# A transformer block on one core: x loaded first, k in chunks on GpSimd's queue, the last head's projection two steps later, tables loaded in idle time

### Which function is being tuned?

```python
ada = silu(c) @ Wada + bada                       # c: one row of 512 per batch
shift1, scale1, gate1, shift2, scale2, gate2 = split(ada, 6)
h = ln(x) * (1 + scale1) + shift1                 # x: (2, 2048, 512) float32
q, k, v = h @ Wq + bq, h @ Wk + bk, h @ Wv + bv   # 16 heads of 32
A = softmax(q k^T / sqrt(32))
x = x + gate1 * ((A v) @ Wo + bo)
h2 = ln(x) * (1 + scale2) + shift2
out = x + gate2 * (gelu(h2 @ W1 + b1) @ W2 + b2)  # inner width 1024
```

### Which lines change?

Five things are done. (1) On the sync engine's queue, x's first chunk and three weight pieces are issued ahead of 18 semaphore increments, x ahead of the first modulation weights; ScalarE waits only for c ahead of its first activation, and for the other constants later. (2) ScalarE copies both first row results ahead of the first weight split, and makes the second split after the first chunk's modulation; VectorE makes its part in the same order, and takes the first modulation result ahead of the scaling of x. (3) On GpSimd's queue, k of heads 1 and 0 is loaded in four column chunks, each written to all four row groups by one DMA, instead of one whole copy per row group. Head 0's loads wait until 4 products of the last chunk are made, its low k until 6 are. The last w2 split stands between head 1's loads and head 0's. (4) The first projection's four tiles are laid after steps 9 to 12 of the last head instead of 7 to 10; the reciprocals of the second unit are loaded in two halves with the attention rows between; the copy of a sum moves behind two blocks of the modulation. (5) ScalarE runs one small activation each for Exp and Gelu ahead of their first real use.

```diff
-STEPS_SPLIT, STEP_PROJECT, STEP_TRANSPOSE = (2, 6), 7, 15
+STEPS_SPLIT, STEP_PROJECT, STEP_TRANSPOSE = (2, 6), 9, 15
...
         @block.sync
-            for s in start_at_one:
-                sp.sem_inc(s, START)
...
-            load_ada(0)
             load_x_mixed(0, *ORDER[0])
+            load_ada(0)
             load_ada(1)
             load_w(0)
+            for s in start_at_one:
+                sp.sem_inc(s, START)
             load_w(1)
             load_w(2)
...
-            def load_rec(b, c, dst):
-                for k in range(KC):
+            def load_rec(b, c, dst, parts=range(KC)):
+                for k in parts:
...
-            load_rec(*UNITS[1], [rec1[:, k, :] for k in range(KC)])
+            load_rec(*UNITS[1], [rec1[:, k, :] for k in range(KC)], (0, 1))
             sp.wait_ge(pv_mm, START + G * NT)
             load_oT(*UNITS[1])
+            load_rec(*UNITS[1], [rec1[:, k, :] for k in range(KC)], (2, 3))
...
         @block.gpsimd
+            def load_k_by_chunk(dst, src, g, done):
+                for c in range(NQ):
+                    at = slice(c * CH, (c + 1) * CH)
+                    rows = src[1][g * DH:(g + 1) * DH, at].rearrange("(o d) q -> o d q", o=1).broadcast_to((NQ, DH, CH))
+                    pool.dma_start(dst[:, at].bitcast(F32), rows).then_inc(done, 16)
+
             split_w2(3)
             pool.wait_ge(a_max, FILLS)
-            load_hi(pool, 1, 1, hi1_in)
-            pool.wait_ge(qkv_mm, (NCHUNK - 1) * MM_CHUNK)
-            load_hi(pool, 0, 0, hi0_in)
-            load_k(pool, k_lo[0], qk_lo, 0, lo0_in)
+            load_q(pool, q_hi[1], qk_hi, 1, hi1_in)
+            load_k_by_chunk(k_hi[1], qk_hi, 1, hi1_in)
             split_w2(4)
+            pool.wait_ge(qkv_mm, (NCHUNK - 1) * MM_CHUNK + QUADS_AT[0])
+            load_q(pool, q_hi[0], qk_hi, 0, hi0_in)
+            load_k_by_chunk(k_hi[0], qk_hi, 0, hi0_in)
+            pool.wait_ge(qkv_mm, (NCHUNK - 1) * MM_CHUNK + QUADS_AT[1])
+            load_k_by_chunk(k_lo[0], qk_lo, 0, lo0_in)
...
         @block.scalar
-            consts = ((c_sb[:], cT), (bada_sb[:], badaT), (bq_sb[:, 0, :], bqT), (bq_sb[:, 1, :], bkT), (b1_sb[:], b1T))
+            act.dma_start(c_sb[:], cT).then_inc(c_in, 16)
+            consts = ((bada_sb[:], badaT), (bq_sb[:, 0, :], bqT), (bq_sb[:, 1, :], bkT), (b1_sb[:], b1T))
...
-            act.wait_ge(consts_in, 16 * N_CONST)
+            act.wait_ge(c_in, 16)
...
+            def load_table(function):
+                nc.scalar.activation(table_out[:], minus_half[:, 0:1], function)
...
             take_rows(0)
+            take_rows(1)
             split_hi(0)
-            take_rows(1)
-            split_hi(1)
             act.wait_ge(mod_ok, 2)
             for blk in range(KC):
                 modulate1(0, 0, ORDER[0][0], blk)
+            split_hi(1)
             split_hi(2)
+            act.wait_ge(consts_in, 16 * N_CONST)
...
             chunk(NCHUNK - 1, 1, None)
+            act.wait_ge(ident_ok, 3)
+            load_table(ACT.Exp)
...
             probs(G - 1, between)
-            take_sums(USES_END[:1])
+            load_table(ACT.Gelu)
...
-            modulate3(0)
+            modulate3(0, (0, 1))
+            take_sums(USES_END[:1])
+            modulate3(0, (2, 3))
...
         @block.vector
-            norm1(0, 0)
+            x_stats(0, 0, 0, range(TT))
+            norm_mean(0, stats_ok, mv_ok)
             take_ada(0)
+            norm_apply(0, x1c[0], x1c[0], rstd_ok, xn_ok)
+            take_ada(1)
             split_lo(0)
-            take_ada(1)
-            split_lo(1)
             for blk in range(KC):
                 remainder(0, blk, hT_hi, hTf1, hT[0], hT_lo)
+            split_lo(1)
             split_lo(2)
             norm1(1, 1)
```

More of the change, by code:

```diff
@@ L241, in block_kernel @@
         rstd = sb("rstd", [P, TT])
+        table_out = sb("table_out", [P, 1])
         part_max = sb("part_max", [P, NT, NQ])
@@ L250, in block_kernel @@
         sel = tmp3[:, 1, P + B * P:P + B * P + COL]
+        c_in = sem("c_in")
         consts_in = sem("consts_in")
@@ L384, in block_kernel @@
         LATE_STEP = 11
-        N_CONST = 5
+        N_CONST = 4
         ORDER = [(b, c) for b in range(B) for c in range(CPB)]
@@ L442, in on_all_partitions @@
                 return r.rearrange("(o d) -> o d", o=1).broadcast_to((P, D))
+            load_x_mixed(0, *ORDER[0])
             load_ada(0)
-            load_x_mixed(0, *ORDER[0])
             load_ada(1)
             load_w(0)
+            for s in start_at_one:
+                sp.sem_inc(s, START)
             load_w(1)
@@ L921, in _, with modulate3 @@
             probs(G - 1, between)
-            take_sums(USES_END[:1])
-            def modulate3(n):
+            load_table(ACT.Gelu)
+            def modulate3(n, blocks=range(KC)):
                 b = UNITS[n][0]
                 act.wait_ge(m1_mm, START + n * FB)
-                for blk in range(KC):
+                for blk in blocks:
                     modulate(n, b, blk, h2_mm, h2_lo, hTf3, h2T, MOD_SHIFT2, MOD_SCALE2, h2_hi)
             act.wait_ge(pv_mm, START + (G - 1) * NT + NT - RING + SLOT_HTF3 + 1)
-            modulate3(0)
+            modulate3(0, (0, 1))
+            take_sums(USES_END[:1])
+            modulate3(0, (2, 3))
             act.wait_ge(w2_last_lo, 1)
```

### What does the profiler show before the change?

How to read it: one execution, slowest core, us unless ns; L and a number is a source line. 1 busy time by engine, 2 the same in 40 slices (tenths; PEclk the granted TensorE clock), 3 DMA queues, 4 the chain that set the end, 5 groups by cost and what they waited for, 6 DMA issues and landing times.

```text
span 2407.8 us, 48495 instructions
## 1 busy us (share of the span) xinstructions
PE 2355.9 (98%) x19312; PEld 1340.1 (56%) x19312; DVE 1743.4 (72%) x2866; ACT 1403.7 (58%) x2591; POOL 1672.5 (69%) x806
## 2 busy tenths in 40 slices
PE   6999989999999999999999999999999989999998
PEld 4788864444444444444444444444444458888887
DVE  4445747888888888888888888888888656656653
ACT  3232317777777777777777777777777642222221
POOL 0001029999999999999999999999999842233320
PEclk9999999999999999999999999999999989999999
DMA  8566452333323232322323232322323222222210
GB/s 278 186 206 202 134 169 70 75 73 69 82 62 86 61 86 60 79 60 60 78 62 77 57 81 56 83 56 65 74 63 72 68 85 80 70 70 70 71 36 35
DMA packets 208653, 211.14 MB, mean 88 GB/s; under 512 B 116253, under 2 KB 149021, under 8 KB 198889
## 3 DMA queue, kind: packets, MB, share of 16 engines
q1 hardware_dynamic: 204898, 200.91, 32.0%
q0 software_dynamic: 1248, 5.51, 0.9%
q10 hardware_dynamic: 2280, 1.63, 0.3%
HBM read 147.11 MB, written 60.59 MB: 86 GB/s over the span
## 4 chain that ended last, share of the span: by engine, by line
PE 93%; ACT 2%; DMA 2%; DVE 1%; issue 1%; SPq 0%; POOL 0%; ACTq 0%; POOLq 0%
PE ps L1411 21%; PE ps L1268 20%; PE ps L1387 11%; PE ps L1375 11%; PE ps L1518 7%; PE ps L1400 7%; PE ps L1389 6%; PE ps L1391 5%; PE ps L1396 3%; DMA q_lo<-work 1%; PE ps L1277 1%; ACT work L871 1%; PE ps L1308 1%; DVE acts_r L1146 0%; DVE stats L990 0%
## 5 line engine op out<-in xcount | busy, mean ns | idle before, releaser
L1106 DVE TENSOR_REDUCE part_max<-ps 128x1 f32<-128x512 f32 x1968 | 1222.2, 682 | 265.1 <-PE ps L1375 265.1
L893 ACT ACTIVATE work<-ps 128x512 f32<-128x512 f32 x2048 | 1057.8, 603 | 322.7 <-PE ps L1396 280.3
L742 POOL TENSOR_TENSOR work<-work 128x1024 f32<-128x1024 f32 x314 | 740.6, 2413 | 34.8 <-ACT work L893 34.3
L742 POOL TENSOR_TENSOR gate<-gate,work 128x1024 f32<-128x1024 f32 x288 | 675.1, 2401 | 14.9 <-ACT work L893 14.9
L1411 PE MATMUL ps<-work 128*32 128x512 f32 x4096 | 546.6, 606 | 0.1
L1375 PE MATMUL ps<-acts_r 32*128 32x512 f32 x1328 | 412.4, 471 | 3.3 <-ACT work L893 1.8
L1268 PE MATMUL ps<-acts_r,weights_r 128*128 128x512 f32 x1536 | 381.7, 399 | 4.6 <-DVE acts_r L1018 3.9
L1268 PEld LDWEIGHTS ps<-acts_r,weights_r 128*128 128x128 f32 x1536 | 292.0, 192 | 69.9 <-issue 4.7
L1387 PEld LDWEIGHTS ps<-acts_r 32*128 32x128 f32 x1408 | 141.6, 182 | 305.2 <-DVE part_max L1106 175.2
L1387 PE MATMUL ps<-acts_r 32*128 32x512 f32 x1408 | 291.5, 466 | 1.4 <-issue 0.8
L1389 PE MATMUL ps<-acts_r 32*128 32x512 f32 x1408 | 252.6, 393 | 0.0
(11 more groups left out here) (104 smaller groups left out, 2816.1 us busy)
## 6 DMA issues: line engine op xcount, KB each, us to landing
acts_r<-k_lo SPq DMA_DIRECT2D x124, 256.0 KB, 4.6
acts_r<-k_hi SPq DMA_DIRECT2D x120, 256.0 KB, 4.6
work<-in_x SPq DMA_DIRECT2D x16, 1024.0 KB, 6.2
q_hi<-work SPq DMA_DIRECT2D x32, 256.0 KB, 2.7
q_lo<-work SPq DMA_DIRECT2D x32, 256.0 KB, 3.3
k_hi<-work SPq DMA_DIRECT2D x32, 256.0 KB, 2.5
k_lo<-work SPq DMA_DIRECT2D x32, 256.0 KB, 3.2
v_rows<-work SPq DMA_DIRECT2D x32, 256.0 KB, 2.0
```

Source lines behind the costliest of these rows:

```text
L742: nc.gpsimd.tensor_tensor(acc[:, at], first, prob[:, t % RING, at], ALU.add).then_inc(add_ok, 1)
L893: nc.scalar.activation(prob[:, t % RING, j * CH:(j + 1) * CH], ps[:, bank, :], ACT.Exp, scale=SCALE).then_inc(exp_ok, 1)
L1106: nc.vector.tensor_reduce(part_max[:, r * TT + q // NQ, q % NQ:q % NQ + 1], ps[:, bank, :], AX.X, ALU.max).then_inc(a_max, 1)
```

### How long did it take before?

| | before |
|---|---|
| median of 3 runs | 2410.32 us (2405.26 to 2411.59) |
| the profiled execution | 2409.57 us, span 2407.8 us |
| busy: TensorE, VectorE, ScalarE, GpSimd | 98%, 72%, 58%, 69% |
| chain that ended last | PE 93%, ACT 2%, DMA 2%, DVE 1%, issue 1% |
| granted TensorE clock, mean | 0.99 |

### What did the forecast say?

TensorE is busy for 98% of the span, so only idle gaps and slow stretches behind them can be gained: 1 + 8 + 1.3 + 6.4 + 3.5 = 20.2 us, from 2410.3 to 2390 us, range 2383 to 2399 us.

### Did it help?

New time over old: 0.9975, so close to no change.

| | before | after |
|---|---|---|
| median of 16 runs each | 2410.24 us (2405.26 to 2412.15) | 2403.20 us (2399.58 to 2408.85) |
| ratio, 95% interval | | 0.9975 (0.9968 to 0.9983) |
| the profiled execution: span | 2407.8 us | 2400.3 us |
| granted TensorE clock, mean | 0.99 | 0.995 |

The change is worth 6 us (0.25%, 4 to 8), where 20 were forecast. The two traces differ by 7.5 us. The table takes them apart at landmarks that both have. One pair of traces has the chance of two executions in it. Of the kernel before there is only the one trace.

The account below looks back on a forecast made before the run.

Parts of the forecast that it names:

- the last chunk before attention: Last chunk before attention: with only head 1's loads ahead of stores, most of 9 us (maxima wait, slow clock) goes: 8 us.
- The last head: First projection in the last head: two steps of about 3.2 us fill the wait for attention rows' remainders: 6.4 us off.
- The Exp table: First probabilities: the table of Exp comes off, saving 1.3 of the 1.8 us wait.
- Behind the last head: After the last head: shorter transposes' wait, perhaps less slow clock, shorter other wait for remainders: 3.5 us in all.
- moving a sum's copy: Transposes behind the last head: their wait of 2.9 us should lose the 1.3 us of a sum's copy.
- The wait of 2.4 us for the second unit's remainders: Behind the last head: second unit's attention rows load about 4 us sooner, which should shorten this 2.4 us wait.
- The start: Kernel start: first product of chunk 0 some 2.5 us earlier, at about 25.8 us, but little lasts: 1 us counted.
- the rival: Chunked k lands slowly, delaying head 1's quads and head 0; 12 us wait, near 2412 us; no chance of its own.

### Why was the prediction wrong: a collision was moved, not removed?

**The main cause.** Of the 20 us that were forecast, 8 were to come from the last chunk before attention, and none did that could be measured. There TensorE waited 6.2 us before the second quad (four score products of head 1, made ahead for its row maxima) and ran at clock 0.50 behind it, since q stores landed late behind GpSimd's loads of heads 0 and 1. The forecast reasoned that with only head 1's loads ahead of the q stores, the wait would go. The q stores did land sooner, in 5 to 7 us. But head 0's loads, held back until four products were done, now ran beside the k stores of the same chunk: one took 11.06 us, and TensorE waited 5.0 us before the third quad and ran at 0.50 behind it. The changed kernel's busy time by stretch shows the DMA engines full while that k store is under way (their share is the column before the last):

```profile
325.00:335.00 10.00, 9.17 (x37) 6.39 (x36) 3.89 (x6) 1.37 (x2) 2.68 (x4) 1.00 1.05 226
335.00:345.00 10.00, 4.96 (x14) 2.87 (x13) 4.64 (x8) 2.86 (x4) 0.00 (x0) 0.75 0.67 186
```

Two runs settle it. With GpSimd's loads put back in their old order and form, and all else changed, the kernel took 2403.7 us, a ratio of 0.9978 to the kernel before against 0.9975 with the new order. With the 2 MB of head 0's k not loaded at all it took 2392.6 us (0.9936), 9.4 us less than the changed kernel, with no wait for maxima. So the price of the collision was read well, 9 us; the step that failed was "with only head 1's loads ahead of the stores, most of this goes", which took "moved away from these stores" for "away from all stores". The new wait differs between executions: with the new loads in place, the longest was 1.8 to 6.2 us in four traces, and the stretch from the first load to head 0's first score took 45.7 to 49.1 us, in the mean 0.2 us less than the 47.7 of the kernel before. The chunk's q and k all pass through two staging buffers before they are stored, so a late store of any of them can stop the same chain. A load order that keeps head 0's k clear of every such store wasn't tried.

The Trainium skill ("DMA: Bandwidth & Descriptors", "Queues, rings and completion order") has each DMA engine take turns between the queues that have work for it; that loads of one queue delay stores of another, as here, where k_lo stores landed in 3.2 us in the median of the kernel before and one took 11.06, agrees with that, while no run here shows the turns themselves.

**The last head.** The forecast took off the whole wait for the remainders, 4.0 us, and 2.4 us of slow clock, 6.4 in all. The mechanism was right: the wait went, and in the changed kernel's trace the clock stayed at 1.00. With the shift alone undone the kernel took 2407.9 us (0.9993), so it is worth 4.3 us by the times, give or take 3. By the traces it is 4.2, from a mean of 43.6 us without it and 39.4 with it between step 7 and the transposes of step 15, and 3.1 against the kernel before alone. So this term of the sum was 2 to 3 us too large. What was missed, as the traces suggest, is what TensorE's wait had given to the others. While it waited, no exp was made, GpSimd ran out of work for 8.10 us, and VectorE had fewer of its additions slowed beside it. The four additions of a bias, before and after:

```profile
1907.69 6.82 DVE L1199 TENSOR_TENSOR work<-work,gate_b 128x512 f32<-128x512 f32 x4
```

```profile
1907.40 11.31 DVE L1223 TENSOR_TENSOR work<-work,gate_b 128x512 f32<-128x512 f32 x4
...
1919.15 2.34 DVE L1226 TENSOR_TENSOR w_r<-work,w_r 128x512 fp32r<-128x512 f32 x1
1921.42 0.68 DVE L1183 TENSOR_TENSOR tmp<-ps,gate 128x512 f32<-128x512 f32 x1
```

They end 4.2 us later (1918.7 for 1914.5 us), the first product with the gate begins at 1921.42 instead of 1917.87 us, and the third projected tile waits 1.5 us for it. Another 1.15 us went into a wait for ScalarE in step 8, where nothing of the projection now covers the exps. The wait for the gate's product came in two of the six traces with the shift, that for ScalarE in all six, so the worth of the shift varies from run to run.

**The Exp table.** The forecast counted the 1.3 us of loading the table of Exp, which ScalarE now does in idle time, and overlooked that TensorE's clock had fallen behind the wait of 1.75 us, to a mean of 0.57 from 360 to 368 us. In the changed kernel's trace it stays at 1.00 there, and from head 0's first score to the store of its first sum it takes 12.1 us instead of 16.0, the largest gain of all in this pair of traces. Without the preload alone the kernel took 2406.2 us (0.9993), 4.3 us more, give or take 3. Three of six kernels with the preload show a slow stretch at this place all the same, so its mean worth by the traces is 2.4 us; the term of 1.3 was too small. The Trainium skill ("ScalarE: Activation LUTs", "What ACT_TABLE_LOAD costs") has 1283 ns for the load itself, which the trace's 1.28 us matches, and another 1380 ns of draining with each switch; here the engine had been idle for 13.88 us and its first exp began 0.02 us behind the load, so no such part was paid.

**Behind the last head.** 3.5 us were forecast: 1.3 from moving a sum's copy, the rest from less waiting and less slow clock in the first MLP products. The pair of traces gains 2.6 us, all in the second part, but 1.5 of that is how the clock ran in this execution: the 48 matmuls of the second unit's projection took 11.20 us for 12.69, while five of the seven kernels with this part took 12.5 to 12.8. In the mean of the traces this part gave 0.8 us. The 1.3 us came to nothing, since the stretch from the transposes to the MLP takes 10.9 us as before. The transposes' wait did shrink, from 2.95 to 1.31 us, but TensorE then waited 3.75 us instead of 0.75 for ScalarE's last copies of sums. The Gelu table, loaded "in idle time", stands in ScalarE's chain right ahead of the modulation that TensorE waits for, while at its old place, at the first gelu, ScalarE was idle. Yet without this load alone the kernel was not faster (2405.8 us, 0.9986), and the stretch shrank by 0.7 us only, since a copy of a sum then waited for its store. The wait of 2.4 us for the second unit's remainders was to shrink and still takes 2.1 us (1.7 to 3.0 in the other runs), though their rows were asked for 3.8 us sooner, counted from the transposes.

**The start.** One us was forecast. The first product of chunk 0 began at 25.65 us instead of 28.28, as forecast, and at 73 us the two traces are 0.1 us apart. By GpSimd's first load of head 1 it is 0.2 us in this pair and 1.0 in the mean of seven traces, of which 0.1 had come by 73 us; the rest is the clock, which fell for a while between 73 and 120 us in the kernel before (mean 0.96) and in three of the seven, and in four did not. So what the start itself gave is nearer 0.1 us than 1. Also as forecast, VectorE's chain of the third remainder and the second x was reached only 0.3 us sooner, since the second weight's split now stands in front of it.

**How the miss adds up.** By the means of the traces the change gave 6.1 us of the 20.2: the last chunk fell short by 7.8, the last head by 3.3, the part behind it by 2.7.

**What held, and the rival.** The direction was right, and the rival, in which head 1's k comes late for the first quad and head 0 waits for its low part, didn't come: the first quad and head 0 begin without such a wait.

### What carries over to other kernels?

When loads delay stores, count the bytes and the buffers that wait over the whole stage, not over the one store that the trace blames: moving loads behind it helps only if nothing waits for what they meet next. Leaving the suspected load out tells in one run what the collision is worth, and putting the old order back tells in another whether the change has touched it. A wait that is taken away also takes away the rest that it gave to other engines. A wait of 1.75 us on TensorE can cost more than that again in clock (here 2.6 of the 3.9 us), so look at the granted clock behind every wait before it is priced. And price a part from several traces: one pair had 2.6 us behind the last head where the mean had 0.8.

### What did the runs show of the hardware that was not expected?

- The clock falls behind short waits in some executions and not in others. After a wait of 1.75 us for the Exp table it fell in both traces that have that wait, 0.57 and 0.62 in the mean over 8 us; with only 0.5 us left of it, it fell at that place in three of six traces.
- Additions on VectorE of 128x512 elements in SBUF took 2.88 us each beside GpSimd's additions in the changed kernel; in the kernel before, where GpSimd stopped at 1912.76 us, the last of the four took 0.68 us:

```profile
1913.83 0.68 DVE L1199 TENSOR_TENSOR work<-work,gate_b 128x512 f32<-128x512 f32 x1
```

  The Trainium skill ("Trainium Architecture — The Big Picture", "What this means for kernel authors") has these two engines contend for a shared pair of SBUF ports, and this trace agrees.
- The same 3.7 MB of GpSimd's loads took 26.0% of 16 DMA engines over 52 us as row copies and 32.8% as column chunks, with 832 and 3520 packets.
